# Experts' outputs weighed by one wide multiply per four experts on VectorE and summed by GpSimd

### What is the reference?

```python
x = x + attn_a(layernorm(x))
x = x + ffn(layernorm(x))
x = x + attn_b(layernorm(x))
x = x + ffn(layernorm(x))

def ffn(h):                                   # 16 experts
    rw = gating(h)                            # routing weights, tokens x 16
    q, k, v = (einsum('btc,ech,bte->bth', h, w, rw) for w in (q_proj, k_proj, v_proj))
    ao = causal_softmax(q @ k.T / sqrt(128)) @ v
    return einsum('bth,ehc,bte->btc', ao, o_proj, rw)
```

### Which lines change?

In step "ob" VectorE now reads the bank once: one multiply of 128x512 elements by the routing weights (each weight broadcast over 128 channels) writes the four weighed parts into a slot of `xs`, the buffer that also holds the experts' inputs in "bc". Group 0 of tile t goes to slot t % 2, the others in turn to slots 2 and 3. GpSimd adds the slots of groups 1, 2 and 3 to that of group 0 (128x512 each), folds the result in two steps (256 columns, 128 columns), and adds it to the residual. A slot is written again only after the GpSimd operation that read it, and the first four "bc" multiplies of the next stage wait for the last readers of their slots. The squares for the l2 norm move from `xs` to `qkvT`. The durations given to `in_order`, some places of steps, and all values of the two tables of preferences change too.

```diff
-B_AT = {7: ('B', 'bp', 1), 15: ('B', 'bp', 2), 18: ('B', 'bp', 3), 23: ('B', 'bo'), 31: ('B', 'br')}
+B_AT = {7: ('B', 'bp', 1), 15: ('B', 'bp', 2), 18: ('B', 'bp', 3), 28: ('B', 'bo'), 32: ('B', 'br')}
...
-ROUTE_AT = {0: ['ln'], 1: ['sq'], 2: ['tr'], 3: ['gl'], 5: ['ge'], 10: ['gt']}
+ROUTE_AT = {0: ['ln'], 1: ['sq'], 3: ['tr', 'gl'], 4: ['ge'], 9: ['gt']}
...
     if k == "ob":
-        return [("pe", .65), ("dve", 1.42)] + [("act", .1)] * (s == last_out("F2"))
+        adds = [("pool", 1.18)] if s[3] else []
+        if s[3] == NE // EG - 1:
+            adds += [("pool", .73), ("pool", .4), ("pool", .4)]
+        return [("pe", .65), ("dve", .69)] + adds + [("act", .1)] * (s == last_out("F2"))
...
+def part_of(t, q):
+    return 2 + (3 * t + q - 1) % 2 if q else t % 2
+
+def slot_before(t, q):
+    if q == 0:
+        return [("done", t - 2, 0)] * (t > 1)
+    n = 3 * t + q - 3
+    return [("add", n // 3, n % 3 + 1)] * (n >= 0)
+
+def slot_last(slot):
+    return [("done", 2, 0), ("done", 3, 0), ("add", 3, 2), ("add", 3, 3)][slot]
...
-        f_sq = xs[:, 0].rearrange("p (t c) -> p t c", t=NT)
+        f_sq = qkvT[:, 0].rearrange("p (t c) -> p t c", t=NT)
...
@@ GpSimd
+                    elif k == "ob":
+                        t, q = s[2:]
+                        res = res_x if g == "F1" else res_z
+                        to = xs[:, part_of(t, 0)]
+                        if part == 0:
+                            sig = free[bank_of(s)]
+                            wait_apart(pool, sig.sem, sig.at(batch["body"], s))
+                            if q > 1:
+                                wait_apart(pool, out_add[g].sem, out_add[g].at(b, (t, q - 1)))
+                            v.tensor_tensor(out=to, in0=to, in1=xs[:, part_of(t, q)], op=ALU.add).then_inc(out_add[g].sem, 1)
+                        elif part < 3:
+                            sig, key = (out_add[g], (t, q)) if part == 1 else (out_fold[g], (t, 0))
+                            wait_apart(pool, sig.sem, sig.at(b, key))
+                            n = TOK // 2 // part
+                            v.tensor_tensor(out=to[:, 0:n], in0=to[:, 0:n], in1=to[:, n:2 * n],
+                                            op=ALU.add).then_inc(out_fold[g].sem, 1)
+                        else:
+                            wait_apart(pool, out_fold[g].sem, out_fold[g].at(b, (t, 1)))
...
+                            v.tensor_tensor(out=res[:, t], in0=to[:, 0:C], in1=res[:, t],
+                                            op=ALU.add).then_inc(out_done[g].sem, 1)
...
@@ VectorE
+                        else:
+                            f = "F2" if g == "R" else "F1"
+                            if batch[f] is not None:
+                                out_slot(dve, f, batch[f], *slot_last(e))
                         v.tensor_tensor(out=xs[:, e % 4], in0=filled_bank(bank_of(s))[:, :], in1=f_xT[:, :],
                                         op=ALU.mult).then_inc(free[bank_of(s)].sem, 1)
...
-                        src = filled_bank(bank_of(s))
-                        for j in range(EG):
-                            e = q * EG + j
-                            if j:
-                                dve.wait_ge(out_sum[g].sem, out_sum[g].at(b, (t, e - 1)))
-                            elif q:
-                                wait_step((g, "ob", t, q - 1))
-                            i = v.scalar_tensor_tensor(res[:, t], src[:, j * P:(j + 1) * P], rw[:, F.index(g), t, e:e + 1], res[:, t],
-                                                       ALU.mult, ALU.add)
-                            if j < EG - 1:
-                                i.then_inc(out_sum[g].sem, 1)
-                        i.then_inc(free[bank_of(s)].sem, 1)
+                        for x in slot_before(t, q):
+                            out_slot(dve, g, b, *x)
+                        shape = [P, EG, C]
+                        v.tensor_tensor(out=xs[:, part_of(t, q)].rearrange("p (e c) -> p e c", e=EG),
+                                        in0=filled_bank(bank_of(s))[:, :].rearrange("p (e c) -> p e c", e=EG),
+                                        in1=rw[:, F.index(g), t, q * EG:(q + 1) * EG].unsqueeze(2).to_broadcast(shape),
+                                        op=ALU.mult).then_inc(free[bank_of(s)].sem, 1)
```

More of the change, by code:

```diff
@@ L289, in needs, with also, ends @@
     return [(x, 0) for x in n]
+def part_of(t, q):
[7 more added lines that the diff above has]
+    return [("done", 2, 0), ("done", 3, 0), ("add", 3, 2), ("add", 3, 3)][slot]
+def also(s, n):
+    def ends(f, kind, t, q):
+        x = (f, "ob", t, q if kind == "add" else NE // EG - 1)
+        return x, 2 if kind == "add" else 5
+    if s[1] == "ob" and n == 1:
+        return [ends(s[0], *x) for x in slot_before(*s[2:])]
+    if s[1] == "bc" and n == 1 and s[3] < AHEAD:
+        return [ends("F2" if s[0] == "R" else "F1", *slot_last(s[3]))]
+    return []
 def frees(s):
@@ L318, in lane @@
     return engine, stage in "QA", "" if engine == "pool" else k
[L322 to L490, removed]
@@ new lines @@
+PREFER = {'A': 188,
+          'B': 71,
+          'F1': -25,
+          'F2': -10,
+          'Q': 573,
+          'R': 38,
+          'bc': 24,
+          'bo': -7,
+          'bp': 434,
+          'bq': -823,
+          'br': -297,
+          'bv': -67,
+          'bx': -59,
+          'g': 173,
+          'ge': -252,
+          'gl': -43,
+          'gt': -39,
+          'ln': 35,
+          'mm': -48,
+          'o': 68,
+          'ob': 60,
+          'pp': -24,
+          'pt': 41,
+          'qk': -311,
+          'qkve': -23,
+          'r': 59,
+          's': -298,
+          'sq': -409,
+          'ss': -48,
+          't': 26,
+          'tp': 707,
+          'tr': -275,
+          'v': -280,
+          'vt': 209,
+          ('act', 'A'): -71,
+          ('act', 'B'): 111,
+          ('act', 'F1'): -560,
+          ('act', 'F2'): -430,
+          ('act', 'Q'): -89,
+          ('act', 'R'): 8,
+          ('act', 'av'): 335,
+          ('act', 'bc'): 523,
+          ('act', 'bo'): -43,
+          ('act', 'bp'): -163,
+          ('act', 'bq'): -94,
+          ('act', 'br'): -138,
+          ('act', 'bv'): -39,
+          ('act', 'bx'): -480,
+          ('act', 'g'): 54,
+          ('act', 'ge'): -28,
+          ('act', 'gl'): -220,
+          ('act', 'gt'): -34,
+          ('act', 'ln'): 160,
+          ('act', 'mm'): 4,
+          ('act', 'o'): -361,
+          ('act', 'ob'): 11,
+          ('act', 'pp'): 41,
+          ('act', 'pt'): -227,
+          ('act', 'qk'): -63,
+          ('act', 'qkve'): -30,
+          ('act', 'r'): 50,
+          ('act', 's'): -177,
+          ('act', 'sc'): 473,
+          ('act', 'sq'): 31,
+          ('act', 'ss'): 198,
+          ('act', 't'): 202,
+          ('act', 'tp'): 109,
+          ('act', 'tr'): -266,
+          ('act', 'v'): -32,
+          ('act', 'vt'): -35,
+          ('dve', 'A'): 780,
+          ('dve', 'B'): -69,
+          ('dve', 'F1'): 250,
+          ('dve', 'F2'): -367,
+          ('dve', 'Q'): -726,
+          ('dve', 'R'): -75,
+          ('dve', 'av'): 75,
+          ('dve', 'bc'): 3,
+          ('dve', 'bo'): 4,
+          ('dve', 'bp'): -2,
+          ('dve', 'bq'): -60,
+          ('dve', 'br'): 26,
+          ('dve', 'bv'): -21,
+          ('dve', 'g'): 98,
+          ('dve', 'ge'): 12,
+          ('dve', 'gl'): -128,
+          ('dve', 'gt'): 172,
+          ('dve', 'ln'): 120,
+          ('dve', 'o'): -22,
+          ('dve', 'pp'): 234,
+          ('dve', 'pt'): -76,
+          ('dve', 'qk'): 90,
+          ('dve', 'qkve'): -33,
+          ('dve', 'r'): -89,
+          ('dve', 's'): 147,
+          ('dve', 'sc'): 115,
+          ('dve', 'sq'): 168,
+          ('dve', 'ss'): -5,
+          ('dve', 'tp'): -342,
+          ('dve', 'tr'): -8,
+          ('dve', 'v'): 110,
+          ('dve', 'vt'): -175,
+          ('pe', 'A'): -73,
+          ('pe', 'B'): 43,
+          ('pe', 'F2'): 140,
+          ('pe', 'Q'): 5,
+          ('pe', 'R'): 1205,
+          ('pe', 'av'): 98,
+          ('pe', 'bc'): 65,
+          ('pe', 'bo'): 112,
+          ('pe', 'bp'): -77,
+          ('pe', 'bq'): -1,
+          ('pe', 'br'): 31,
+          ('pe', 'bv'): 25,
+          ('pe', 'bx'): -102,
+          ('pe', 'g'): -4,
+          ('pe', 'ge'): -8,
+          ('pe', 'gl'): 163,
+          ('pe', 'gt'): 47,
+          ('pe', 'ln'): -137,
+          ('pe', 'mm'): -140,
+          ('pe', 'o'): -241,
+          ('pe', 'ob'): -255,
+          ('pe', 'pp'): 188,
+          ('pe', 'pt'): 567,
+          ('pe', 'qk'): -18,
+          ('pe', 'qkve'): 110,
+          ('pe', 'r'): 260,
+          ('pe', 's'): -134,
+          ('pe', 'sq'): 45,
+          ('pe', 'ss'): -63,
+          ('pe', 't'): -85,
+          ('pe', 'tp'): 208,
+          ('pe', 'tr'): -82,
+          ('pe', 'v'): -43,
+          ('pe', 'vt'): 427,
+          ('pool', 'A'): -39,
+          ('pool', 'B'): -46,
```

(219 more changed lines are left out.)

130 lines of the change are left out of this document (3 added, 127 removed).

### Where does the old version spend its time?

One profiled execution on the slowest core, in us unless ns is written; L12 is line 12 of the kernel. 1 busy time (PEld: TensorE's weight loads), 2 busy tenths in 40 slices (PEclk: granted clock), 3 DMA queues, 4 the chain that ended last, 5 costly groups with the idle time before them and its releaser, 6 DMA issues.

```text
span 4205.0 us, 68621 instructions
## 1 busy us (share of the span) xinstructions
PE 3592.7 (85%) x19335; PEld 2031.2 (48%) x19335; DVE 2675.9 (64%) x8217; ACT 1982.0 (47%) x4925; POOL 1402.6 (33%) x1188
## 2 busy tenths in 40 slices
PE   1879998989999898989999898989999899676576
PEld 0645655454545455454545455554545455232222
DVE  2233656676767667676767677676767677756654
ACT  2655564545555454545555454545555454121121
POOL 0001132333434332333434342333434343434341
PEclk9979998999999999999999999999999999787777
DMA  5332221212112111212112111212112111000000
GB/s 167 102 98 75 76 91 33 76 49 68 57 42 71 51 61 37 76 49 68 57 41 71 51 61 42 71 52 68 54 46 67 52 61 33 1 3 1 3 3 3
DMA packets 184082, 229.89 MB, mean 55 GB/s; under 512 B 14969, under 2 KB 163834, under 8 KB 166266
## 3 DMA queue, kind: packets, MB, share of 16 engines
q1 hardware_dynamic: 175226, 220.77, 16.3%
q10 hardware_dynamic: 8448, 4.20, 0.3%
HBM read 145.26 MB, written 79.69 MB: 53 GB/s over the span
## 4 chain that ended last, share of the span: by engine, by line
PE 46%; DVE 29%; issue 9%; ACT 3%; POOL 2%; DVEq 1%; DMA 1%; POOLq 0%; ACTq 0%; SPq 0%
PE bank_X L1612 21%; DVE res_z L1527 7%; DVE res_x L1527 5%; PE bank_X L1727 3%; PE bank_OV L1691 3%; PE bank_S L1612 3%; PE bank_S L1670 3%; DVE L L1469 3%; PE bank_TP L1680 2%; PE bank_X L1766 2%; DVE W L987 2%; DVE gt L1343 2%; PE bank_X L1752 1%; PE bank_TP L1612 1%; DVE xs L1510 1%
## 5 line engine op out<-in xcount | busy, mean ns | idle before, releaser
L1612 PE MATMUL bank_X<-FPT,wf 128*128 128x512 f16 x4608 | 1138.3, 389 | 39.6 <-POOL FPT L1112 39.6
L1112 POOL TENSOR_TENSOR FPT<-xs,FPT 128x512 f16<-128x512 f32 x512 | 604.0, 1183 | 1187.2 <-ACT FPT L1145 1184.6
L1612 PEld LDWEIGHTS bank_X<-FPT,wf 128*128 128x128 f16 x4608 | 424.0, 100 | 580.3 <-issue 168.0
L1145 ACT ACTIVATE FPT<-xs 128x512 f16<-128x512 f32 x512 | 320.3, 628 | 810.6 <-DVE xs L1510 810.6
L1510 DVE TENSOR_TENSOR xs<-bank_X,f_xT 128x512 f32<-128x512 f32 x512 | 352.6, 689 | 485.2 <-PE bank_X L1727 472.7
L1211 ACT ACTIVATE L<-L,nmx 128x256 f32<-128x256 f32 (+1 forms) x1024 | 480.9, 471 | 219.9 <-DVE nmx L1469 217.6
L1612 PE MATMUL bank_X<-wf,qkvT 128*128 128x512 f16 x1536 | 426.7, 404 | 98.3 <-DVE res_x L1527 47.8
L1469 DVE CUSTOM_DVE_ANT_0 L<-bank_S,E 128x256 f32<-128x256 f32 (+1 forms) x1024 | 346.4, 387 | 222.2 <-PE bank_S L1670 157.3
L1691 PE MATMUL bank_OV<-V,PT 128*128 128x64 f32 x3584 | 468.2, 273 | 4.0 <-DVE AO L1479 3.1
L1691 PEld LDWEIGHTS bank_OV<-V,PT 128*128 128x128 f32 x3584 | 455.2, 195 | 30.3 <-issue 9.2
L1145 ACT ACTIVATE PT<-bank_TP 128x512 f32<-128x512 f32 (+1 forms) x512 | 275.1, 537 | 335.3 <-PE bank_TP L1680 334.0
(11 more groups left out here) (204 smaller groups left out, 4668.5 us busy)
## 6 DMA issues: line engine op xcount, KB each, us to landing
E<-bias_scratch SPq DMA_DIRECT2D x128, 1024.0 KB, 4.8
bias_scratch<-G SPq DMA_DIRECT2D x128, 512.0 KB, 4.5
bias_scratch<-E SPq DMA_DIRECT2D x8, 1024.0 KB, 10.7
res_a<-in_L_attn_a_X SPq DMA_DIRECT2D x16, 256.0 KB, 2.9
out<-res_z ACTq DMA_DIRECT2D x16, 256.0 KB, 2.3
V<-in_L_attn_a_Wq SPq DMA_DIRECT2D x1, 512.0 KB
V<-in_L_attn_a_Wk SPq DMA_DIRECT2D x1, 512.0 KB
V<-in_L_attn_a_Wv SPq DMA_DIRECT2D x1, 512.0 KB
```

What stands on the lines that cost most here:

```text
L1112: v.tensor_tensor(out=xparts[:, e % 4, 1], in0=xs[:, e % 4], in1=xparts[:, e % 4, 0], op=ALU.subtract).then_inc(lo_pool[g].sem, 1)
L1145: return v.activation(dst, src, ACT.Copy, scale=scale)
L1612: last = mm(to, w(i), xv(j), start=start and n == 0, stop=stop and n == 2)
```

### What were the times without the change?

| | |
|---|---|
| median of 3 runs | 4212.8 us (4207.0 to 4220.1) |
| profiled execution: its own time, span of its trace | 4206.9 us, 4205.0 us |
| TensorE matmul (PE) busy | 3592.7 us, 85% |
| VectorE (DVE) busy | 2675.9 us, 64% |
| ScalarE (ACT) busy | 1982.0 us, 47% |
| GpSimd (POOL) busy | 1402.6 us, 33% |
| mean granted TensorE clock | 0.928 |

### What was predicted before the run?

TensorE was taken to set the pace while all stages overlap, VectorE to bound the output stretches after the last attention batch; 4213 - 60 (overlapped part) - 28 (tail) = 4125 us, range 4040 to 4220 with 8 chances in 10.

### Faster or slower?

The edit saved 3.1% of the run time.

The changed kernel takes 4083.2 us (median of 4 runs, 4080.6 to 4087.6) beside 4216.5 us for the kernel before on the same chip (4 runs, the three of above among them). The ratio is 0.969, 95% interval 0.966 to 0.971: 3.1% faster. The profiled execution has a span of 4078.8 us.

The account below looks back on a forecast made before the run.

Parts of the forecast that it names:

- TensorE sets the pace in the overlapped bodies: Overlapped part: TensorE idles some 16 us per batch, about 5 of it comes back, 60 us for 12 full batches.
- VectorE loses 360 us: Whole kernel: four fused adds removed for each of 512 groups (713 us), one multiply each put in (353 us).
- a stage of its own is bound by GpSimd: Tail, four output stages alone: about 25 us with gaps becomes 20 us, bound by GpSimd, 5 us gained in each.
- two tail stages that share VectorE with the second attention: Tail: some 10 us gained in the two output stages that share VectorE with routing or the second attention.
- VectorE bounds those stretches outright: After the last attention batch: at 4185 to 4200 us VectorE is busy 13.2 us, TensorE only 6.5.
- the tail's 28 us: Six output stages of the tail: their gains, less about 2 us each for the longer end of a tile's sum.
- The way to the other side: GpSimd sums late, next stage's multiplies wait 4 us in each of 32 stages; about 4250 us; slower given 0.19.

Follow-up runs that it names:

- Two edits at the end of the body: New sums with old tables, plus either VectorE summing the second mixture's last tile (4262.0 us) or TensorE's last transposes and projections moved behind the last output group (4268.3 us).

### Why was the prediction right in the time, and where its steps missed?

The forecast was 4125 us, a gain of 88 us, two thirds of it from the overlapped bodies (a body is one pass of the pipeline) and a third from the tail (the last bodies, which have no attention A). Measured were 4083 us, a gain of 133.

The main cause: the new sums take work off VectorE in the two stages of a body where the experts' outputs are weighed and VectorE holds up TensorE. With the lists of steps the same on every engine, the old fused adds take 4273.8 us and the new sums 4083.2; the two output stages of a full body shrink from 50.0 and 47.9 us to 42.1 and 37.4. With the wide multiply kept and its sums made by VectorE itself, in the same lists, it is 4301.6 us. The new tables of preferences, from which the lists come, win nothing as a whole without the sums: with the old fused adds the new lists cost 64 us (4273.8 beside 4210.1). The new sums with the old tables take 4271.9 us, but in a third order, since the lists are built from the tables and from the steps' durations, which are new too; how the new sums do in the very order of the kernel before was not run.

Point by point:

- *TensorE sets the pace in the overlapped bodies, and VectorE fills the stretches where outputs are summed: some 5 us per body come back, 60 us.* The place was right; measured are 6.9 us per body, 76 us in 11 bodies. But this is the net of two larger terms, of which the forecast had neither: over the 11 bodies the new lists with the old sums lose 96.6 us (2598.3 to 2694.9), and the new sums win 172.6 (to 2522.3). That the net lies near 60 is luck. Against the kernel before, the output stages give 10.2 us per body (45.1 and 44.6 to 42.1 and 37.4), the core of the second mixture (from its first matmul on experts' inputs to its output stage) 2.2, and the hand-overs (from VectorE's last weighing to TensorE's next matmul on experts' inputs) take back 3.8 and 3.0. It is not shown that GpSimd's late sums cost this: with the old sums in the same lists, where GpSimd sums nothing, the two hand-overs are 8.2 and 8.7 us beside 6.9 and 10.3.
- *VectorE loses 360 us.* It lost 221. The multiplies were sized right (686 ns), and the replaced instructions gave 372 us; but VectorE's other small instructions became slower beside GpSimd, by about 150 us (372 less 221). The order is not the reason: with the lists the same, VectorE lost 210 us (2664.2 to 2454.5), where the replaced instructions gave 373.
- *In the tail, a stage of its own is bound by GpSimd at 12 x 1.18 + 4 x 1.5 = 20 us and so gains 5 us.* This term was mis-sized. Two of the four such stages were undisturbed: they took 25.1 us before and 26.8 and 27.4 after, GpSimd's end included, a loss of 2 us. The other two went from 38.1 and 32.6 us to 37.0 and 29.0, and with the old sums in the same lists they take 36.6 and 29.5, so the sums gave little or nothing there too. The estimate left out that each of a tile's six GpSimd instructions depends on the one ahead of it. The timeline of GpSimd for one such tile, in the last stage of the changed kernel (start, us, what; in brackets the idle time before and what ended it):

```profile
4057.15 1.26 POOL L1208 TENSOR_TENSOR xs<-xs 128x512 f32<-128x512 f32 x1
4058.59 1.27 POOL L1208 TENSOR_TENSOR xs<-xs 128x512 f32<-128x512 f32 x1 [0.18 <-POOL xs L1208]
4060.03 1.27 POOL L1208 TENSOR_TENSOR xs<-xs 128x512 f32<-128x512 f32 x1 [0.18 <-POOL xs L1208]
4061.48 0.73 POOL L1213 TENSOR_TENSOR xs<-xs 128x256 f32<-128x256 f32 x1 [0.18 <-POOL xs L1208]
4062.39 0.46 POOL L1213 TENSOR_TENSOR xs<-xs 128x128 f32<-128x128 f32 x1 [0.18 <-POOL xs L1213]
4063.02 0.45 POOL L1220 TENSOR_TENSOR res_z<-xs,res_z 128x128 f32<-128x128 f32 x1 [0.18 <-POOL xs L1213]
4063.43 1.26 POOL L1208 TENSOR_TENSOR xs<-xs 128x512 f32<-128x512 f32 x1
```

A tile takes 6.28 us (4057.15 to 4063.43), four of them 25.1, and not 20: the adds are 1.27 us instead of 1.18, and five gaps of 0.18 us lie between. The same tile on VectorE shows who waits:

```profile
4060.00 0.69 DVE L1630 TENSOR_TENSOR xs<-bank_X,rw 128x512 f32<-128x512 f32 x1 [0.16 <-POOL xs L1208]
4061.45 0.69 DVE L1630 TENSOR_TENSOR xs<-bank_X,rw 128x512 f32<-128x512 f32 x1 [0.75 <-POOL xs L1208]
4064.84 1.29 DVE L1630 TENSOR_TENSOR xs<-bank_X,rw 128x512 f32<-128x512 f32 x2 [2.70 <-POOL xs L1208]
```

- *In the two tail stages that share VectorE with the second attention some 10 us come back each, since VectorE bounds them.* They went from 57.8 and 57.5 us to 39.0 each, GpSimd's end included, but the sums had no part in it: with the old fused adds in the new lists they take 38.8. The whole tail is 625.5 us with the old sums in those lists and 627.5 with the new. "VectorE bounds those stretches outright" was wrong here: the same work of VectorE took 19 us less when the order of steps changed. That the tail's 28 us came out as 41.5 is luck, as the sums were not the cause.
- *The tables of preferences* had no term in the sum. This was the largest omission: with the old sums the new lists win 43.5 us in the tail (669.0 to 625.5) and lose 96.6 in the full bodies, and with the new sums and the old tables the time was 1.4% longer than before and not shorter.
- *The clock* had no term either. The same 19,335 matmuls were busy 3592.7 us before and 3553.1 after, 40 us less. About 24 of these are the clock: of the matmuls' busy time 393 us lay in stretches at the lower of its two levels before and 345 after, and there a matmul takes about twice as long, so half of the difference is lost or won. With the old sums in the new lists 604 of 3683.1 us lay there, so some 130 of the 193 us between that profile and the changed kernel's are matmuls at the lower clock. How much of it follows from the gaps was not tried by a run of its own. TensorE in the kernel before, at the change from one body to the next:

```profile
2126.58 4.02 PE L1612 MATMUL bank_X<-FPT,wf 128*128 128x512 f16 x9 [3.24 <-POOL FPT L1112]
...
2139.12 2.12 PE L1612 MATMUL bank_X<-FPT,wf 128*128 128x512 f16 x9
```

The stage view of the same places (length, busy us of PE, PEld, DVE, ACT and POOL, then the granted clock):

```profile
2126.50:2130.60 4.10, 4.02 (x10) 1.26 (x10) 1.19 (x5) 0.00 (x0) 0.00 (x0) 0.50 0.25 72
2136.00:2142.00 6.00, 5.57 (x27) 2.23 (x25) 3.73 (x7) 1.74 (x3) 3.41 (x3) 1.00 0.01 3
```

From 2118.7 to 2126.6 us TensorE had run only three single matmuls, with four gaps of 0.79 to 3.24 us between and behind them. Then nine matmuls take 4.02 us at a granted clock of 0.50, which is 1.2 GHz; 12 us later nine of the same shape take 2.12 us at 1.00, which is 2.4 GHz.

- *The way to the other side: GpSimd finishes late, and the next stage waits some 4 us in each of 32 stages, 4250 us in all.* With the new tables it did not come to that. With the new sums and the old tables the time was 4272 us, and the wait is there: VectorE's first inputs for the next body wait 4.2 us per body for GpSimd, and in two stages of the tail, where GpSimd makes the second attention's products between the sums, TensorE waits 15 us. Two edits at the end of the body won 10 and 4 us, no more than the scatter of the runs, but they shortened the hand-over there by 1.7 and 0.4 us only and left the tail's two waits as they were; so they do not show what the waits cost. Part of the loss lies elsewhere: the core of the second mixture is 4.4 us per body longer than before (77.8 beside 73.4), and its cause stays open.

### What carries over to other kernels?

When a change moves work between engines under a fixed order of steps, price the order as a term of its own: run the new arithmetic in the old order and the old arithmetic in the new one, and see that the old order is really the old one. Here the old tables with the new durations made a third order. Each half can lose where both together win, and part of the gain can be the order's alone. And size a helper engine's stage by its chain of dependent instructions with the gaps between them, and not by the sum of their durations.

### What did the runs show of the hardware that was not expected?

Some of VectorE's small SBUF instructions last until the end of a GpSimd instruction that runs at the time. In the groups of VectorE, the cast that begins the three-part weights takes 195 ns in the kernel before,

```profile
L1389 DVE CAST rwsp<-gb 128x64 f32<-128x64 bf16 x32 | 6.2, 195 | 1.1
```

and 605 in the changed kernel:

```profile
L1496 DVE CAST rwsp<-gb 128x64 f32<-128x64 bf16 x32 | 19.4, 605 | 1.1
```

Its timeline beside GpSimd's shows one of them start 0.05 us after a GpSimd add and end with it:

```profile
2056.80 1.27 DVE L1496 CAST rwsp<-gb 128x64 f32<-128x64 bf16 x1
...
2058.23 1.27 DVE L1630 TENSOR_TENSOR xs<-bank_X,rw 128x512 f32<-128x512 f32 x2
```

```profile
2056.75 1.28 POOL L1208 TENSOR_TENSOR xs<-xs 128x512 f32<-128x512 f32 x1 [4.79 <-DVE xs L1630]
```

Of the changed kernel's 64 casts from gb to rwsp, 42 ran beside a GpSimd instruction and took 505 ns in the mean, and 22 ran without one and took 185. The wide multiply, which reads PSUM, keeps its 686 ns, and the reductions of 64 to 4 columns keep their 219 ns. The Trainium skill's page "SBUF — State Buffer", section "Who interferes with whom", says that VectorE and GpSimd share one pair of ports, that whichever comes first holds it for its whole instruction, and that casts and two-input instructions within SBUF can be blocked, while those with one SBUF input are not if they run outside the modes that use both ports. The trace agrees in both halves: 195 to 605 ns for the cast, 686 and 690 ns for the two multiplies from PSUM.

The Trainium skill's page "GPSIMD Engine Reference", section "Engine selection", advises VectorE for elementwise adds, GpSimd being about twice as slow. Here the add took 1280 ns on GpSimd. On VectorE 365 of 384 took 0.69 us and the others up to 3.3, 780 ns in the mean, so alone VectorE was about 1.8 times as fast. Giving the adds to GpSimd was 218 us faster all the same (4083.2 beside 4301.6): with them on VectorE the output stages of a full body take 51.7 and 44.8 us and not 42.1 and 37.4.
